# The maximum of k: as the bias of 16 exponentials a row tile, in place of a broadcast addition

**Trace summary.** The page is one execution under the profiler, slowest core; times in us unless marked ns, Lnnn a source line. Parts: engine busy times, 40 slices in busy tenths (PEclk is TensorE's granted clock), DMA queues, the critical chain, the costliest instruction groups (busy, mean ns, idle before and its releaser), DMA issues.

```text
span 2853.7 us, 49562 instructions; the slowest of 8 cores (2849.0 to 2853.7 us)
## 1 busy us (share of the span) xinstructions
PE 2835.6 (99%) x17550; PEld 1647.1 (58%) x17550; DVE 2021.6 (71%) x2573; ACT 1001.4 (35%) x2387; POOL 574.2 (20%) x452
## 2 busy tenths in 40 slices
PE   9999999999999999999999999999999999999998
PEld 4444444444444444448888888888844444444444
DVE  8877698888776666765666666665668676777763
ACT  4544300104655655565343434343311111111112
POOL 1011133331423322230111111111122121221211
PEclk9999999999999999999999999999999999999999
DMA  6677633356545533459766665765553333333331
GB/s 206 194 234 231 203 115 122 114 182 164 143 115 148 139 84 111 104 144 234 189 191 192 176 190 158 211 175 166 191 184 119 140 125 133 133 133 127 139 127 51
DMA packets 273410, 444.96 MB, mean 156 GB/s; under 512 B 181888, under 2 KB 183952, under 8 KB 263184
## 3 DMA queue, kind: packets, MB, share of 16 engines
q1 hardware_dynamic: 237088, 309.13, 37.4%
q0 software_dynamic: 36080, 132.67, 13.4%
HBM read 270.29 MB, written 128.98 MB: 140 GB/s over the span
## 4 chain that ended last, share of the span: by engine, by line
PE 93%; DMA 3%; DVE 2%; issue 1%; ACT 1%; SPq 0%; DVEq 0%; ACTq 0%
PE p L1192 14%; PE p L1194 14%; PE p L1237 13%; PE p L1238 13%; PE p L996 8%; PE p L999 8%; PE p L998 8%; PE p L1141 2%; PE p L1142 2%; PE p L1143 2%; PE p L1145 2%; PE p L1146 2%; PE p L1144 2%; DMA gsl<-w2r 2%; PE p L1072 1%
## 5 line engine op out<-in xcount | busy, mean ns | idle before, releaser
L1192 PE MATMUL p<-boph,w1s 128*128 128x256 bf16 x3584 | 783.2, 273 | 1.1 <-issue 0.8
L1194 PE MATMUL p<-bopl,w1s 128*128 128x256 f16 x3584 | 783.2, 273 | 0.0
L1192 PEld LDWEIGHTS p<-boph,w1s 128*128 128x128 fp8e4 x3584 | 350.6, 98 | 44.6 <-issue 3.8
L1194 PEld LDWEIGHTS p<-bopl,w1s 128*128 128x128 fp8e4 x3584 | 350.7, 98 | 40.4
L1237 PE MATMUL p<-w2b,fS 128*128 128x512 fp8e4 x768 | 291.1, 379 | 2.1 <-DVE rb L2425 2.1
L1238 PE MATMUL p<-w2b,lS 128*128 128x512 fp8e4 x768 | 291.1, 379 | 0.0
L1451 ACT ACTIVATE qs<-qb,nma 128x64 f32<-128x64 f32 x480 | 159.2, 333 | 173.4 <-DVE qb L2161 173.4
L1237 PE MATMUL p<-w2b,fA 128*128 128x512 fp8e4 x512 | 194.0, 379 | 0.0
L1238 PE MATMUL p<-w2b,lA 128*128 128x512 fp8e4 x512 | 194.0, 379 | 0.0
L1528 ACT ACTIVATE st<-p,b_c,hs 128x256 f32<-128x256 f32 x128 | 72.2, 564 | 315.2 <-PE p L1194 315.2
L2281 DVE TENSOR_TENSOR lA<-fA 128x2048 f16<-128x2048 f32 x48 | 139.7, 2911 | 59.3 <-DMA fA<-hd 59.3
(11 more groups left out here) (347 smaller groups left out, 5892.6 us busy)
## 6 DMA issues: line engine op xcount, KB each, us to landing
hd<-st POOLq DMA_DIRECT2D x128, 512.0 KB, 6.0
fA<-hd SPq DMA_DIRECT2D x64, 1024.0 KB, 7.7
gsl<-w1r SPq DMA_DIRECT2D x32, 512.0 KB, 4.9
gsl<-w2r SPq DMA_DIRECT2D x32, 512.0 KB, 6.2
wsl<-w1r SPq DMA_DIRECT2D x32, 512.0 KB, 4.4
xt<-xtm SPq DMA_DIRECT2D x32, 512.0 KB, 4.6
x1bd<-x POOLq DMA_DIRECT2D x32, 512.0 KB, 3.6
vsl<-w2r SPq DMA_DIRECT2D x32, 512.0 KB, 4.2
```

What stands on the lines that cost most here:

```text
L1192: e.matmul(bank[:, 0:256], w1s[:, j, i, c, :], boph[g % 2][:, x, c, :], start=(not adds and c == 0), stop=False, skip_group_check=adds)
L1194: last = e.matmul(bank[:, 0:256], w1s[:, j, i, c, :], bopl[g % 2][:, x, c, :], start=False, stop=(c == 3), skip_group_check=adds)
```

**Old kernel.**

| | before |
|---|---|
| median of 3 runs | 2855.26 us (2854.71 to 2859.59) |
| the profiled execution: time | 2855.24 us |
| its span, slowest core | 2853.7 us |
| TensorE busy | 2835.6 us (99%) |
| VectorE busy | 2021.6 us (71%) |
| ScalarE busy | 1001.4 us (35%) |
| GpSimd busy | 574.2 us (20%) |
| TensorE between 200 and 270 us | 70.00 us of 70 |
| VectorE, ScalarE in the same 70 us | 49.71, 33.19 us |

**Reference program.**

```python
q_kern = exp(q - max(q over the 64 columns of a head))
k_kern = exp(k - max(k over the 64 columns of a head))
kv = einsum('bhsd,bhse->bhde', k_kern, v)
k_sum = sum(k_kern over s)
y = einsum('bhqd,bhde->bhqe', q_kern, kv) / (einsum('bhqd,bhd->bhq', q_kern, k_sum) + 1e-6)
x = layernorm(x + y @ Wo.T + bo)
x = layernorm(x + relu(x @ ternary(W1).T + b1) @ ternary(W2).T + b2)
```

**Patch.** VectorE still takes the negated maximum of each head, and no longer adds it to the tile. ScalarE takes 16 exponentials of 64 columns a tile, each with its head's negated maximum as bias. The counts of the semaphore `v_km` follow.

```diff
     def n_km(n, k):
-        return 2 * n + k if n < 2 else 3 * n - 2 + k
+        return n + k if n < 2 else 2 * n - 2 + k
...
         def k_exp(m, r):
-            e.wait_ge(v_km, n_km(2 * m + r, 3 if m else 2))
-            e.activation(kk[r][:], kk[r][:], AF.Exp).then_inc(s_kexp, 1)
+            e.wait_ge(v_km, n_km(2 * m + r, 2 if m else 1))
+            for h in range(H):
+                last = e.activation(kk[r][:, h * HD:(h + 1) * HD], kk[r][:, h * HD:(h + 1) * HD], AF.Exp,
+                                    bias=nmk[r][:, h:h + 1])
+            last.then_inc(s_kexp, 1)
...
             e.tensor_reduce(one(nmk[r]), heads(kk[r]), axis=AX.X, op=OP.max, negate=True).then_inc(v_km, 1)
-            e.wait_ge(v_km, n_km(n, 2 if m else 1))
-            e.tensor_tensor(heads(kk[r]), heads(kk[r]), one(nmk[r]).broadcast_to([128, H, HD]),
-                            op=OP.add).then_inc(v_km, 1)
```

**Predicted.** TensorE was taken to bound the stage of k's exponentials. VectorE's 39 us saved and ScalarE's 89 us added were both hidden, summing to zero on TensorE: 2855.3 us, range 2852 to 2859, with 0.92 for within 0.2%.

**Outcome.** Change in run time: +0.91%.

The changed kernel took 2882.12 us at the median (2881.03 to 2883.25) against 2855.24, a ratio of 1.0091 (95% interval 1.0073 to 1.0108). The range of 2852 to 2859 us missed it. Every core shows the loss: in the profiled executions the spans of the eight cores grew by 15.9 to 25.8 us.

What follows compares the result with a forecast made beforehand.

Steps and rivals of the forecast that it cites:

- VectorE's saving is hidden: Stage of k: removing 32 broadcast additions of 1226 ns saves VectorE 39 us, worth zero on TensorE.
- The size on ScalarE: Exponentials of k: 16 pieces at 0.24 us, about 3.8 us a tile, adding about 89 us over 32 tiles.
- I expect it to stay off TensorE's path: Chain to k's exponential; tightest in the first round, ending near 65.4 us, 1.1 us before the products reading it.
- later rounds leave it more room: Rounds after the first: more room than its 1.1 us, with ScalarE idle for much of the stage.
- The chain from maximum to exponential: Per k tile, maximum to finished exponential: loses VectorE's 1.2 us, gains ScalarE's 2.8, 1.6 us net.
- The strongest way to slower: In-order ScalarE delays copies of u2k and u2v: 0.5 us in 14 rounds, 2862 us; over 0.2% slower: 0.05.

**Why the prediction was wrong.**

**The main cause.** Cutting each exponential of k into 16 pieces with a bias makes a tile of 128 x 1024 take 3.9 us on ScalarE instead of 1.04. In rounds 2 to 7 of the first stage ScalarE also reads most of the 64 slabs of the weights W1 and W2 (128 x 1024 each, in two buffers), and there its ordered program has no slack, although it is busy less than half of the time: it waits again and again for slabs whose transfers wait for ScalarE to have read a buffer. These waits did not shrink when the exponentials grew (79.4 us before, 79.9 us after, over five rounds). Two tiles a round add 5.7 us of work to that loop, which at 39.5 us was already 1 us longer than TensorE's round; 4.5 us of them lengthened it, to 44.0 us. By round 7 ScalarE was 27.2 us later than before, and TensorE, whose round went from 38.5 to 45.3 us over four rounds, 28.4 us. With the old form (VectorE's addition, one full-width exponential) put back in those six rounds alone the kernel took 2855.7 us; with 60 of the slabs' 64 transfers left out and all pieces in place, 2855.2 us. The changed kernel takes 2882.1, the kernel before 2855.2.

**VectorE's saving is hidden: right.** The prediction put the 39 us that VectorE saves at nothing. With the addition taken out alone the kernel took 2858.2 us against 2858.1 for the kernel before beside it. With the addition kept and the exponentials cut, a bias in each, it took 2886.0 against the same 2858.1: the loss comes from ScalarE's longer tiles, and no run shows a part of it that comes from VectorE.

**The size on ScalarE: right.** The prediction took 0.24 us a piece from the exponentials of q and reckoned 3.8 us a tile and 89 us in all. Measured: 3.91 us and 89.3 us. The Trainium skill, "ScalarE: Activation LUTs", section "What ACT_TABLE_LOAD costs", gives 186 ns + 0.833 ns a column for an activation with immediate operands, 93 ns more for a bias read from memory, and an overlap of 93 ns between neighbours. By that, an estimate of 239 ns a piece of 64 columns without and 332 with a bias; the traces agree, with medians of 240 and 334.

**"I expect it to stay off TensorE's path", "later rounds leave it more room": the step that failed.** The prediction checked the room in the first round. That held: the second exponential of the round ended at 65.4 us, as reckoned, and the first products that read k start at 66.5 us in both traces. For the later rounds the room was taken for granted, with ScalarE's idle time as the reason. The late rounds do have room: there ScalarE idles 19 us in one piece until VectorE delivers, as in this row of before (start, duration, in brackets the idle time):

```profile
502.05 1.06 ACT L1385 ACTIVATE kk<-kk 128x1024 f32<-128x1024 f32 x1 [19.20 <-DVE kk L2025]
```

Rounds 2 to 7 have none. A row that would have warned is the chain of what ended last, asked for that stretch alone. Of before, 140 to 300 us, by line (`gsl` are the slabs, `kk` the tiles of k):

```profile
by line: DMA gsl<-w2r 26.9%; PE p L996 12.9%; PE p L999 12.8%; PE p L998 12.7%; issue 8.8%; ACT gsl L1349 6.3%; DMA gsl<-w1r 3.5%; PE p L1072 2.5%; ACT wring L1334 2.2%; ACT kk L1385 1.6%; DVE xS L1755 1.3%; DVE wring L1854 1.2%; DVE wsl L1
```

and of after:

```profile
by line: DMA gsl<-w2r 35.2%; ACT kk L1386 12.9%; issue 10.9%; DMA gsl<-w1r 7.5%; ACT gsl L1349 6.7%; PE p L996 5.0%; PE p L999 4.9%; PE p L998 4.8%; ACT wring L1334 1.7%; DVE xlo L1777 1.5%; DVE xS L1758 1.3%; DVE xS L1755 1.3%; DVE u3v L19
```

Before the change, 30.4% of the chain there were already transfers of slabs and 1.6% exponentials of k, while TensorE waited 0.2 us from 40 to 660 us. Both hold at once: ScalarE's copy of the starting value u2v came every 39.5 us there, against 38.4 in late rounds, while TensorE kept to 38.5. TensorE was living off a lead, and its one wait, between 265 and 270 us, fits a lead that had just run out. After, the exponentials have 12.9% of that chain.

**The chain from maximum to exponential, "1.6 us net": the wrong chain.** The sum let VectorE's 1.2 us pay for part of ScalarE's 2.8. But in these rounds the maximum had long been there when the exponential started behind a slab (for 9 us in the round looked at), so nothing was paid back, and both tiles count each round, not one: 5.7 us a round.

**The strongest way to slower: named rightly, priced far too low.** The prediction said that longer exponentials push back the copies of u2k and u2v, 0.5 us in each of 14 rounds, 2862 us in all. The copy of u2v does end the largest share of TensorE's new waits, 9.8 us. But it isn't the copy's place that counts: with it moved ahead of the first exponential the kernel still took 2879.9 us, and TensorE waited 17.3 us for VectorE's part of v instead. The cost is 4.5 us a round in five rounds (22.8 us) and 4.4 us already gathered at the copy of round 2 (118.10 to 122.52 us): 27.2 us, and not 0.5 us in each of 14 rounds.

**TensorE's clock, which no step had.** TensorE's new waits are 18.4 us and the stage is 28.1 us longer. In the remaining time TensorE runs at a lower granted clock behind a wait. The windows of after in round 5 (start and end; busy us and instructions of TensorE, its weight loads, VectorE, ScalarE, GpSimd; then TensorE's granted clock, the DMA share and GB/s):

```profile
250.00:255.00 5.00, 4.03 (x19) 1.63 (x17) 0.00 (x0) 2.48 (x8) 0.00 (x0) 1.00 0.56 191
255.00:260.00 5.00, 1.89 (x5) 0.73 (x6) 1.29 (x2) 5.00 (x21) 0.00 (x0) 0.72 0.23 92
260.00:265.00 5.00, 5.00 (x15) 1.81 (x14) 2.59 (x5) 4.49 (x13) 0.69 (x1) 0.59 0.14 20
265.00:270.00 5.00, 5.00 (x25) 2.17 (x24) 4.90 (x9) 1.06 (x4) 0.69 (x1) 1.00 0.80 243
...
310.00:315.00 5.00, 4.93 (x12) 1.75 (x13) 3.02 (x5) 1.63 (x3) 0.00 (x0) 0.50 1.00 372
```

TensorE is busy for only 1.89 us from 255 to 260 us, and in the next 5 us it is busy throughout and gets through 15 matmuls instead of 25, at a mean clock of 0.59, which is mostly 1.2 GHz and for the rest 2.4 GHz. The mean of 0.95 from 140 to 340 us is about 10 us of full speed. The Trainium skill, "TensorE: Matmul & The Clock Gate", section "What's actually happening", says that the clock knows these two states only and that activity decides between them; the windows fit, as their means lie between 1.00 and the 0.50 of the last one, right behind another wait. How the 27 us would split had the clock stayed up wasn't tried, so what the clock costs is not shown. It may be nothing: ScalarE's loop sets the round, no wait of ScalarE for TensorE is in the trace from 140 to 340 us, and TensorE's lower speed may fall into time that it would otherwise wait. In the run with the copy moved the mean clock was 0.97 instead of 0.95 in these 200 us, and the time 2.2 us below the changed kernel's, with overlapping ranges.

The same windows show the loop: the two tiles of exponentials run from 253.6 to 261.8 us, and the DMA share falls to 0.23 and 0.14, as the next slab's transfer waits for ScalarE.

**What stays open.** Leaving the slabs' transfers out removed both the loop through two buffers and some 40% of the DMA traffic of these rounds (126 GB/s instead of 217). Which of the two matters, and whether a third buffer alone would have absorbed the pieces, wasn't tried.

**What to carry to other kernels.**

An engine that is busy half of the time has slack only if what it waits for doesn't wait for it. Where a helper task (here the slabs, two buffers, refilled on read) shares an in-order program with the main work, each us added anywhere in that program can lengthen the round; take the chain of what ended last for each part of a stage by itself, and compare the helper engine's round there with that of the bottleneck engine. A difference of 1 us a round (39.5 against 38.5) is a lead being used up, even while nothing waits. And before cutting one wide activation into 16, price the tile: here 1.04 us whole, 2.43 us in pieces, 3.91 us in pieces with a bias.

**What the runs showed of the hardware that was not expected.**

- A bias read from SBUF costs ScalarE 94 ns per instruction even when the instruction has only 64 columns: 240 ns without (2.43 us a tile) and 334 with (3.91 us). Over 16 pieces that is 1.5 us a tile, and in this kernel the difference between a loss of 28.0 us with the bias and of 11.2 us without it.
- TensorE's page share stayed at 99% busy while 27 us were lost; the number of matmuls in a window (1072 against 1252 in 200 us) and the granted clock (0.95) told it at once.
